# Gram blocks of four groups instead of eight in a DLRM tower kernel

## The chip, the cores and the metric

The kernel runs on one core of a Trainium2 chip. The metric is the device time of one execution in microseconds (us); the profile adds the span from the first to the last instruction and a record for each instruction of each engine: TensorE (PE, with its weight loads as PEld), VectorE (DVE), ScalarE (ACT), GpSimd (POOL), and the queues of DMA issues on SyncE (SPq), ScalarE (ACTq) and GpSimd (POOLq).

## The reference

For each of 2048 samples the model looks up one row of 128 numbers in each of 27 tables, takes the dot products of all pairs of the 27 rows, puts 16 dense features behind the 351 products, and runs three dense layers.

```
e = stack([tbl_f[ids[:, f]] for f in range(27)], axis=1)      # (2048, 27, 128)
dot = einsum('bnd,bmd->bnm', e, e)
z = dot[:, c, r]                     # r, c = tril_indices(27, k=-1): 351 pairs
h = concatenate([z, dense_ctx], axis=1)                       # (2048, 367)
h = maximum(h @ W_top1 + b_top1, 0)                           # 512
h = maximum(h @ W_top2 + b_top2, 0)                           # 256
y = h @ W_top3                                                # (2048, 1)
```

## The kernel before

The batch is cut into 8 chunks of 256 samples, and a chunk into two halves of 128. Rows reach SBUF in two ways.

**Gathers.** For 16 of the tables GpSimd issues indirect DMAs (L514), one for each table and half: four fill one of four `rows` buffers. TensorE turns the four into columns (`gather`, L546, "gather_ps"), and ScalarE copies the bank into `emb` (L691). The next DMAs into a `rows` buffer wait until TensorE has read it.

**Lookups.** The other 11 tables, of 1000 rows each, lie in SBUF as a high and a low part (`table_hi`, `table_lo`). VectorE makes one-hot matrices from the ids (L838), in a ring of 8 buffers. A *unit* is one buffer: TensorE multiplies it with two table rows per partition, high and low, four matmuls in all (`lookup_unit`, L561, "lookup_ps"). Four units make a table, and ScalarE copies its bank into `emb` (L702). There are 44 units in a chunk.

**Grams.** The dot products are matmuls of `emb` with itself. A *group* is four samples: two matmuls of 52 weight columns by 54 moving columns, one in each half of the array's columns, each of two samples. Only the blocks of one sample with itself are read later. `T_PER_BANK` groups fill one of two PSUM banks `gram_ps`; that is a *block* (`gram_bank`, L590), and ScalarE evicts it with one copy into `gram` (`copy_grams`, L333). The trace has two records for each of these fp32 matmuls. SyncE stores the grams of a half to DRAM when its last block is evicted (L348), and reads them back in the layout of the first layer, as `z` (L360). A block waits at its start until the block two before it is evicted (`gram_out`).

**Layers.** `z` is split into high and low (L717, L852); layer 1 is 36 matmuls (L607), layer 2 is 8 (L619), layer 3 is small (L628).

**Order.** TensorE, ScalarE and VectorE go through the same list, `half_order(c, h)`, one for each half chunk: each kind of work is spread over the unit interval by `spread`, where the n-th of N events stands at (n + 0.5) / N of its stretch, and the kinds are merged by position. In the first half of chunk c + 1's lookups (`h == 1`) the grams of the first half of chunk c are spread from 0.08 to 0.94, in the second half (`h == 0`) those of the second half from 0.08 to 0.64. Two chunks are unrolled in a loop of three turns. `last_order` is the end: the grams of chunk 7 with the last gathers, then the last layers. Each engine works its list strictly in order.

Of the kernel before, what the change touches and what calls it, by code (L numbers as in the profile page):

```python
# [68 lines left out]
SLOTS = [list(range(sum(SLOT_SIZES[:g]), sum(SLOT_SIZES[:g + 1]))) for g in range(len(SLOT_SIZES))]  # L69
N_GATHERS = HALVES * len(SLOTS)  # L70

T_PER_BANK = 8
N_GRAMS = LANE // T_PER_BANK
HALF_GRAMS = N_GRAMS // HALVES
GRAM_BANKS = 2
# [115 lines left out]
def dlrm_tower(nc, dense_t, ids, lookup_ids, tables, w1, b1, w2, b2, w3, y_out):  # L191
# [6 lines left out]
    with ExitStack() as ctx:  # L198
# [130 lines left out]
        def copy_grams(b):  # L329

            src = gram_ps[b % GRAM_BANKS][:, 0:T_PER_BANK * COLS].rearrange("m (t n s) -> m n s t", s=PER_TILE, n=FEATURES)
            h, t = b // HALF_GRAMS, b % HALF_GRAMS * T_PER_BANK
            nc.scalar.copy(gram[h][:, :, :, t:t + T_PER_BANK], src).then_inc(gram_out, 1)  # L333

# [197 lines left out]
        def _(pe):  # L532
# [44 lines left out]
            def gram_bank(c, p, b):  # L577
# [7 lines left out]
                pe.wait_ge(gram_out, c * N_GRAMS + b + 1)  # L585
                for t in range(T_PER_BANK):
                    for tile in range(TILES):
                        group = emb[p][:, (b * T_PER_BANK + t) * TILES + tile, :, :].rearrange("d f s -> d (f s)")
                        columns = slice(tile * TILE_COLS, tile * TILE_COLS + FIRST_COLS)
# [358 lines left out]
```

## Time and profile before

| | |
|---|---|
| median of 3 runs | 372.42 us (369.34 to 375.05) |
| the profiled execution | 370.95 us |
| its span | 369.1 us |
| mean granted clock of TensorE | 0.982 of full speed |
| PE busy, instructions | 338.1 us (92%), 4214 |
| PE weight loads busy | 315.4 us (85%) |
| DVE busy | 241.6 us (65%) |
| ACT busy | 150.7 us (41%) |
| POOL busy | 253.3 us (69%) |
| gram matmuls (L590), records | 62.3 us, 2048 |
| gram evictions (L333) | 33.3 us, 64 of 521 ns |

Busy time is the sum of the records of an engine. Matmuls overlap in TensorE's pipeline, so the durations of their records (0.28 us for a lookup matmul) are longer than the distance from one start to the next (0.12 us); what a piece of work costs TensorE is read from starts. A row of the timeline is start, duration, engine, line, operation, output and inputs, and how many alike are merged in it; in brackets stands idle time before it and what ended that.

### The profile page before, as it was taken

The page shows a single profiled execution, that of the slowest core. Times are in us where ns is not written, and L with a number is a line of the kernel's source. Part 1 is how long each engine was busy: PE and PEld are TensorE (multiplying, and loading weights), DVE is VectorE, ACT ScalarE, POOL GpSimd, SP SyncE. Part 2 cuts the span into 40 slices and gives each one's busy share as a digit, 9 for nine tenths or more (in the row PEclk, how much of TensorE's full clock was granted, in tenths as well). Part 3 has the DMA queues.
Part 4 walks back from the last instruction along what each step waited for, and adds up shares of the span by engine and source line. Part 5 has one row for each costly group of instructions (what it writes and reads, how often), then busy time and mean ns, then how long its engine had stood idle before and what let it go on. Part 6 is the DMA issues. An engine that isn't in the chain of part 4 may idle for free.

```text
span 369.1 us, 10450 instructions
## 1 busy us (share of the span) xinstructions
PE 338.1 (92%) x4214; PEld 315.4 (85%) x4214; DVE 241.6 (65%) x738; ACT 150.7 (41%) x310; POOL 253.3 (69%) x269
## 2 busy tenths in 40 slices
PE   0678699999989999999999999999999999997966
PEld 0567589999979999999989999999999999986855
DVE  4889799979854688538974588628883589621010
ACT  2435413444343434444344334444353434446332
POOL 5877777777777777777777777777777777773000
PEclk9988989999999999999999999999999999999989
DMA  7999922765285425653276324753186324634310
GB/s 178 245 260 245 296 74 56 173 128 140 69 190 107 123 58 146 132 117 98 53 193 140 96 67 121 154 128 93 52 210 129 96 64 133 143 82 100 53 39 0
DMA packets 69328, 45.97 MB, mean 125 GB/s; under 512 B 53499, under 2 KB 57843, under 8 KB 69281
## 3 DMA queue, kind: packets, MB, share of 16 engines
q1 hardware_dynamic: 59255, 27.82, 32.8%
q0 software_dynamic: 8384, 17.19, 18.2%
q8 instruction: 33, 0.54, 0.6%
q10 hardware_dynamic: 1642, 0.31, 0.4%
q14 instruction: 14, 0.11, 0.1%
HBM read 39.53 MB, written 5.76 MB: 123 GB/s over the span
## 4 chain that ended last, share of the span: by engine, by line
PE 61%; DMA 14%; POOL 10%; issue 5%; DVE 4%; ACT 2%; SPq 2%; ACTq 1%; POOLq 0%
PE lookup_ps L561 31%; PE gram_ps L590 11%; POOL rows L514 10%; PE layer_ps L607 7%; DMA emb<-tbl 6%; PE gather_ps L546 6%; PE layer_ps L619 5%; DMA rows<-tbl,index 3%; DVE one_hot L838 2%; DMA ids_all<-lookup_ids 2%; DVE table_lo L845 2%; DMA gram_dram<-gram 1%; SPq L360 1%; DMA z<-gram_dram 1%; PE layer_ps L628 1%
## 5 line engine op out<-in xcount | busy, mean ns | idle before, releaser
L514 POOL DMA_INDIRECT rows<-tbl,index x256 | 246.5, 963 | 78.5 <-issue 73.7
L838 DVE TENSOR_SCALAR one_hot<-ids_all,row_number 125x256 fp32r<-125x256 int32 x696 | 217.3, 380 | 80.0 <-PE lookup_ps L561 75.0
L561 PE MATMUL lookup_ps<-one_hot,table_hi 125*128 125x256 f32 x680 | 183.1, 304 | 19.8 <-DVE one_hot L838 19.8
L561 PE MATMUL lookup_ps<-one_hot,table_lo 125*128 125x256 f32 x680 | 169.4, 283 | 0.0
L561 PEld LDWEIGHTS lookup_ps<-one_hot,table_hi 125*128 125x128 f32 x680 | 130.8, 192 | 26.8 <-issue 20.4
L561 PEld LDWEIGHTS lookup_ps<-one_hot,table_lo 125*128 125x128 f32 x680 | 131.2, 193 | 0.2
L590 PE MATMUL gram_ps<-emb 128*52 128x54 f32 x2048 | 62.3, 215 | 2.0 <-ACT emb L691 1.2
L590 PEld LDWEIGHTS gram_ps<-emb 128*52 128x52 f32 x2048 | 54.7, 128 | 10.7 <-issue 3.7
L702 ACT ACTIVATE emb<-lookup_ps 128x256 f32<-128x256 f32 x85 | 35.5, 418 | 51.2 <-PE lookup_ps L561 40.3
L691 ACT ACTIVATE emb<-gather_ps 128x512 f32<-128x512 f32 x64 | 39.0, 610 | 40.2 <-PE gather_ps L546 40.0
L333 ACT COPY gram<-gram_ps 128x432 f32<-128x432 f32 x64 | 33.3, 521 | 51.3 <-PE gram_ps L590 49.5
L546 PE MATMUL gather_ps<-identity,rows 128*128 128x128 f32 x256 | 40.0, 280 | 2.4 <-DMA rows<-tbl,index 2.4
L546 PEld LDWEIGHTS gather_ps<-identity,rows 128*128 128x128 f32 x256 | 30.4, 144 | 3.4 <-DMA rows<-tbl,index 3.2
L607 PE MATMUL layer_ps<-z_hi,w_hi 128*128 128x256 f32 (+2 forms) x96 | 28.3, 295 | 2.1 <-DVE z_lo L852 2.1
L607 PE MATMUL layer_ps<-z_lo,w_hi 128*128 128x256 f32 (+2 forms) x96 | 28.2, 294 | 0.0
L607 PE MATMUL layer_ps<-z_hi,w_lo 128*128 128x256 f32 (+2 forms) x96 | 27.4, 286 | 0.0
L619 PE MATMUL layer_ps<-z,w_sb 128*128 128x256 f32 x84 | 20.5, 380 | 0.5 <-ACT z L740 0.5
L607 PEld LDWEIGHTS layer_ps<-z_hi,w_hi 128*128 128x128 f32 (+2 forms) x96 | 18.8, 196 | 2.4 <-issue 2.3
L607 PEld LDWEIGHTS layer_ps<-z_hi,w_lo 128*128 128x128 f32 (+2 forms) x96 | 19.2, 200 | 0.0
L607 PEld LDWEIGHTS layer_ps<-z_lo,w_hi 128*128 128x128 f32 (+2 forms) x96 | 19.0, 198 | 0.0
L740 ACT ACTIVATE z<-layer_ps,b_sb 128x256 f32<-128x256 f32 x21 | 9.1, 472 | 23.5 <-PE layer_ps L607 20.0
L793 ACT ACTIVATE table_hi<-emb 125x1024 fp32r<-125x1024 f32 x11 | 11.6, 1052 | 15.0 <-DMA emb<-tbl 15.0
(40 smaller groups left out, 105.8 us busy)
## 6 DMA issues: line engine op xcount, KB each, us to landing
ids_all<-lookup_ids SPq DMA_DIRECT2D x43, 256.0 KB
gram_dram<-gram SPq DMA_DIRECT2D x62, 87.8 KB
emb<-tbl SPq DMA_DIRECT2D x11, 448.0 KB
rows<-tbl,index POOLq DMA_INDIRECT x256
z<-gram_dram SPq DMA_DIRECT2D x14, 117.0 KB
ids_all<-lookup_ids SPq DMA_DIRECT2D x7, 128.0 KB
z<-gram_dram SPq DMA_DIRECT2D x7, 91.0 KB
emb<-w SPq DMA_DIRECT2D x3, 192.0 KB
```

Of the source, the lines that this page charges most:

```text
L333: nc.scalar.copy(gram[h][:, :, :, t:t + T_PER_BANK], src).then_inc(gram_out, 1)
L514: pool.indirect_dma_start(rows[g][:, j * DIM:(j + 1) * DIM], None, tables[f], bass.IndirectOffsetOnAxis(index[p][:, h, f:f + 1], 0)).then_ ...
L546: last = nc.tensor.transpose(gather_ps[k % GATHER_BANKS][:, j * P:(j + 1) * P], rows[g][:, j * DIM:(j + 1) * DIM], identity[:, :])
L561: last = nc.tensor.matmul(lookup_ps[lookup_bank(c, p, k)], table[:, k, row, :], one_hot[(units_before(c) + u) % UNIT_RING][:, r, :], start ...
L590: last = nc.tensor.matmul(gram_ps[b % GRAM_BANKS][columns, t * COLS:(t + 1) * COLS], group[:, 0:FIRST_COLS], group, start=True, stop=True)
L607: last = nc.tensor.matmul(layer_ps[bank][:, j * CHUNK:(j + 1) * CHUNK], w_half[0:K_ROWS[k], k, o * P:(o + 1) * P], z_half[0:K_ROWS[k], k, ...
L619: last = nc.tensor.matmul(layer_ps[o][:, 0:CHUNK], w2_sb[:, k, o * P:(o + 1) * P], to.h1[k], start=(k == 0), stop=(k == o1_tiles - 1))
L691: nc.scalar.activation(dst, src, ACT.Copy).then_inc(gather_out, 1)
L702: nc.scalar.activation(emb[p][:, :, len(GATHER) + k, :], src, ACT.Copy).then_inc(lookup_out, 1)
L740: last = nc.scalar.activation(to.h1[o], layer_ps[bank][:, j * CHUNK:(j + 1) * CHUNK], ACT.Relu, bias=b1_sb[:, o:o + 1])
L793: nc.scalar.activation(table_hi[:, k, :, :].rearrange("p r d -> p (r d)"), stage(k % STAGES), ACT.Copy).then_inc(table_hi_ready, 1)
L838: last = nc.vector.tensor_scalar(one_hot[(units_before(c) + u) % UNIT_RING][:, r, :], table_ids, row_number[0:LOOKUP_PARTS, row:row + 1], ...
```

## The change

A block of grams holds four groups instead of eight, so it is half as long: 8 gram matmuls instead of 16, and an eviction of 216 columns instead of 432. There are 8 blocks in a half chunk instead of 4 and 128 in the kernel instead of 64; banks, groups, stores and everything else stay. The place of a block in the order follows from its number, so the blocks also come to stand elsewhere among units and gathers.

```diff
-T_PER_BANK = 8
+T_PER_BANK = 4
 N_GRAMS = LANE // T_PER_BANK
 HALF_GRAMS = N_GRAMS // HALVES
 GRAM_BANKS = 2
```

First, TensorE in the second half of a chunk of the loop, from the middle of its grams on ("x16" is the number of matmuls in the block). Before:

```order
L590 MATMUL gram_ps<-emb 52x54 x16
L561 MATMUL lookup_ps<-one_hot,table_hi 128x256
L561 MATMUL lookup_ps<-one_hot,table_lo 128x256
L561 MATMUL lookup_ps<-one_hot,table_hi 128x256
L561 MATMUL lookup_ps<-one_hot,table_lo 128x256
L546 MATMUL gather_ps<-identity,rows 128x128 x4
L561 MATMUL lookup_ps<-one_hot,table_hi 128x256
L561 MATMUL lookup_ps<-one_hot,table_lo 128x256
L561 MATMUL lookup_ps<-one_hot,table_hi 128x256
L561 MATMUL lookup_ps<-one_hot,table_lo 128x256
L590 MATMUL gram_ps<-emb 52x54 x16
```

The same stretch now:

```order
L590 MATMUL gram_ps<-emb 52x54 x8
L561 MATMUL lookup_ps<-one_hot,table_hi 128x256
L561 MATMUL lookup_ps<-one_hot,table_lo 128x256
L561 MATMUL lookup_ps<-one_hot,table_hi 128x256
L561 MATMUL lookup_ps<-one_hot,table_lo 128x256
L590 MATMUL gram_ps<-emb 52x54 x8
L546 MATMUL gather_ps<-identity,rows 128x128 x4
L561 MATMUL lookup_ps<-one_hot,table_hi 128x256
L561 MATMUL lookup_ps<-one_hot,table_lo 128x256
L561 MATMUL lookup_ps<-one_hot,table_hi 128x256
L561 MATMUL lookup_ps<-one_hot,table_lo 128x256
L590 MATMUL gram_ps<-emb 52x54 x8
```

The first block is followed by one unit and a further half block, and that one stands right ahead of the gather. Over a chunk of the loop there were 8 blocks, 6 of them between lookups and 2 between a gather and a lookup; now there are 16, all of them with a lookup ahead, 11 with a lookup behind and 5 with a gather behind. In the two halves that run before the loop it is the same.

Second, ScalarE's list in the same half, ahead of layer 1 (L691 copies a gather, L702 a lookup, L717 splits z). Before:

```order
L691 ACTIVATE emb<-gather_ps 128x64x8
L333 COPY gram<-gram_ps 128x54x8
L702 ACTIVATE emb<-lookup_ps 128x128x2
L333 COPY gram<-gram_ps 128x54x8
L717 ACTIVATE z_hi<-z 128x256
```

And now:

```order
L333 COPY gram<-gram_ps 128x54x4
L691 ACTIVATE emb<-gather_ps 128x64x8
L333 COPY gram<-gram_ps 128x54x4
L702 ACTIVATE emb<-lookup_ps 128x128x2
L333 COPY gram<-gram_ps 128x54x4
L717 ACTIVATE z_hi<-z 128x256
L333 COPY gram<-gram_ps 128x54x4 x2
```

Twice as many copies of half the size stand among the others, and each gather copy now has a half block's copy on either side.

In `last_order` TensorE has the eight half blocks of the first half in two groups of four around a gather, and the eight of the second half in one row, where it had two and two, and four.

## Rows read from the trace of the kernel before

**Rows 1.** Windows of one chunk each: length, busy time and groups per engine, granted clock, DMA
```profile
141.34:182.70 41.36, 41.36 (x534) 39.09 (x534) 28.24 (x91) 17.31 (x37) 31.31 (x34) 1.00 0.49 115
279.55:320.89 41.34, 41.34 (x535) 39.07 (x534) 28.21 (x91) 17.33 (x38) 31.28 (x34) 1.00 0.47 117
```

**Rows 2.** Waits: who waited for whom, us in total, times, longest
```profile
DVE one_hot L838 <- PE lookup_ps L561: 75.0, 80, 4.2
...
PE gather_ps L546 <- DMA rows<-tbl,index: 2.4, 4, 1.0
```

**Rows 3.** GpSimd: the gathers' durations and times (tile view), and its waits
```profile
L514 POOL DMA_INDIRECT rows<-tbl,index x256: 938/944/1964, 7.8 to 335.5; - x128
...
POOL rows L514 <- issue: 73.7, 240, 0.8
```

**Rows 4.** Timeline around a gram block between lookups: start, duration, engine, line
```profile
251.81 0.28 PE L561 MATMUL lookup_ps<-one_hot,table_lo 125*128 125x256 f32 x1
...
252.02 0.85 PEld L590 LDWEIGHTS gram_ps<-emb 128*52 128x52 f32 x32
252.02 0.98 PE L590 MATMUL gram_ps<-emb 128*52 128x54 f32 x32
...
252.93 0.38 PE L561 MATMUL lookup_ps<-one_hot,table_hi 125*128 125x256 f32 x1
253.04 0.19 PEld L561 LDWEIGHTS lookup_ps<-one_hot,table_lo 125*128 125x128 f32 x1
253.15 0.28 PE L561 MATMUL lookup_ps<-one_hot,table_lo 125*128 125x256 f32 x1
...
255.75 0.28 PE L561 MATMUL lookup_ps<-one_hot,table_lo 125*128 125x256 f32 x1
```

**Rows 5.** TensorE's timeline: a gather between lookups, and a gather with a block behind
```profile
251.02 0.60 PE L546 MATMUL gather_ps<-identity,rows 128*128 128x128 f32 x4
...
251.57 0.28 PE L561 MATMUL lookup_ps<-one_hot,table_lo 125*128 125x256 f32 x1
...
255.87 0.60 PE L546 MATMUL gather_ps<-identity,rows 128*128 128x128 f32 x4
...
257.54 0.28 PE L561 MATMUL lookup_ps<-one_hot,table_lo 125*128 125x256 f32 x1
```

**Rows 6.** TensorE's timeline at the end: gram blocks and gathers of chunk 7
```profile
332.80 1.76 PE L590 MATMUL gram_ps<-emb 128*52 128x54 f32 x64 [0.83 <-issue]
334.49 0.66 PE L546 MATMUL gather_ps<-identity,rows 128*128 128x128 f32 x4
335.07 1.81 PE L590 MATMUL gram_ps<-emb 128*52 128x54 f32 x64
336.81 1.09 PE L546 MATMUL gather_ps<-identity,rows 128*128 128x128 f32 x8
338.25 0.65 PE L546 MATMUL gather_ps<-identity,rows 128*128 128x128 f32 x4 [0.35 <-DMA rows<-tbl,index]
340.11 3.42 PE L590 MATMUL gram_ps<-emb 128*52 128x54 f32 x128 [1.21 <-ACT emb L691]
```

**Rows 7.** TensorE's timeline at one of its waits for gathered rows
```profile
190.12 0.28 PE L561 MATMUL lookup_ps<-one_hot,table_lo 125*128 125x256 f32 x1
191.21 0.66 PE L546 MATMUL gather_ps<-identity,rows 128*128 128x128 f32 x4 [0.81 <-DMA rows<-tbl,index]
```

**Rows 8.** ScalarE's copies by form: busy us, mean ns, idle before
```profile
L691 ACT ACTIVATE emb<-gather_ps 128x512 f32<-128x512 f32 x64 | 39.0, 610 | 40.2 <-PE gather_ps L546 40.0
...
L333 ACT COPY gram<-gram_ps 128x432 f32<-128x432 f32 x64 | 33.3, 521 | 51.3 <-PE gram_ps L590 49.5 <-issue 1.8
...
L754 ACT ACTIVATE h_rest<-layer_ps 128x64 f32<-128x64 f32 x7 | 1.6, 224 | 1.9 <-PE layer_ps L628 1.9
```

**Rows 9.** ScalarE's timeline at the end: the last gather copy and the next eviction
```profile
339.47 0.59 ACT L691 ACTIVATE emb<-gather_ps 128x512 f32<-128x512 f32 x1
341.20 0.52 ACT L333 COPY gram<-gram_ps 128x432 f32<-128x432 f32 x1 [1.14 <-PE gram_ps L590]
```

## The prediction

> **What bounds the kernel now.** I read the windows of whole chunks first. One chunk of the steady loop takes 41.36 and 41.34 us, and TensorE is busy in all of it at the full granted clock, while VectorE (28.2), ScalarE (17.3) and GpSimd (31.3) are not [rows 1]. The waits by engine say the same: VectorE stands 75.0 us waiting for lookup matmuls to free a one-hot buffer, and TensorE's waits for gathered rows come to only 2.4 us in four places [rows 2]. One engine is close behind: GpSimd issues its 256 gathers at 0.944 us each, from 7.8 to 335.5 us, and nearly all its idle time is "issue", 73.7 us in 240 gaps of 0.31, so it runs almost without a real wait [rows 3]. That is 32 x 1.26 = 40.2 us a chunk against TensorE's 41.34. So the end is set by TensorE's instruction stream, start to start. Its busy time cannot price a change there, since ends are modelled; I read starts from the timeline.
>
> **What a gram block costs TensorE.** The reader is to see the starts around one block of 32 records (16 matmuls, two records each). Lookup matmuls are 0.118 us apart, (255.75 - 253.15) / 22. The last one before the block starts at 251.81, the block at 252.02, the next lookup at 252.93 and the one after at 253.15 [rows 4]. From 251.81 to 253.15 are 1.34 us where two lookup steps would be 0.236: the block costs 1.10. Four blocks in a row last 3.42 us and a single one 0.98, so one more block with no change of kind costs (3.42 - 0.98) / 3 = 0.81 [rows 4, 6]. The other 0.29 us is paid per visit, however long the block is: 0.09 going in, 0.20 coming out. After a gather it is the same: 255.87 to 257.54 is 1.67, less the 0.55 that a gather takes with its way back to lookups (251.02 to 251.57), 1.12, so 0.31 per visit [rows 5]. A block followed by a gather has cheaper exits: 332.80 to 334.49 is 1.69 for two blocks (own cost 1.62), 335.07 to 336.81 is 1.74; I take 0.09 out, so 0.18 per visit between a lookup and a gather [rows 6].
>
> The trace also shows why: inside the stream the weight load of the matmul at 253.15 starts at 253.04, ahead of it, but the block's first weight load starts with its first matmul, at 252.02 [rows 4]. The Trainium skill (TensorE: Matmul & The Clock Gate, "Step-by-step: what each phase is for") says that the queue pulls weight loads ahead of running matmuls and that one matmul's drain overlaps the next one's fill. By that rule taken across the border between blocks, cutting blocks in two is free and TensorE's part of the sum would be nothing; the trace disagrees at this border, by the 0.09 and 0.20 us.
>
> **The change part by part.** *Matmuls.* The number and shape of the gram matmuls stay; only the borders are new. Per chunk there were 8 visits, 6 between lookups and 2 after a gather: 6 x 0.29 + 2 x 0.31 = 2.36 us. There are now 16: by the order of instructions 11 end at a lookup and 5 at a gather (none follows one): 11 x 0.29 + 5 x 0.18 = 4.09. That is +1.73 us a chunk. Seven chunk periods hold such half chunks (chunks 0 to 6 of the grams), so **+12.1 us**, all on the bounding engine. Bounds of the price: nothing if the border hides when blocks are short; 8 x 0.31 x 7 = 17.4 us if all 56 new visits cost the full amount.
>
> *Stalls given back.* TensorE waited for gathered rows, 2.05 us of the 2.4 ahead of the tail [rows 2, 6]. Counted by starts each of those three is 0.16 longer than its row says: 190.12 to 191.21, less 0.118, is 0.97 for the 0.81 given [rows 7]. They go, because TensorE will be late by more than that by then while GpSimd keeps its 40.2 us a chunk: **-2.5 us**. GpSimd will begin to wait for freed rows, which costs nothing.
>
> *Evictions.* 64 more ScalarE copies, of half the size. By length, 64 columns take 0.224, 432 take 0.521 and 512 take 0.610 [rows 8], so 216 take about 0.345, between 0.335 and 0.36. ScalarE gets 8 x (2 x 0.345 - 0.521) = 1.35 us a chunk more on 17.3 of 41: hidden behind TensorE. If that cover went, it would be late in the second half chunk, a rival below. The wait of a block for the eviction two blocks before now reaches back half as far. Behind the waiting block stand all lookups, and ScalarE's own queue holds gather copies of 0.61 in the same order. In the loop a lookup unit (0.47) always lies between two blocks, so from the end of one block to the start of the block after next there are at least two units, a half block and borders, 0.94 + 0.41 + 0.5 = 1.85 us, against 0.28 to the start of the copy, 0.345 for it and at most one gather copy, 1.24. Nothing.
>
> *The tail.* The last eight half blocks follow each other with nothing between. A block pair takes 0.81 of TensorE; but the third block needs the first one's copy: 0.41 for the block, 0.28 until its copy starts (340.92, by the 0.81 above, to 341.20), 0.345, and 0.05 back (a copy ends at 340.06 and TensorE starts at 340.11) are 1.08 [rows 6, 9]. That is +0.27 three times, less 0.17 for the shorter last copy: +0.6. The eight ahead stand in two groups of four around a gather: one such wait each, 0.54, of which 0.35 falls into the idle time before the last gather [rows 6]: +0.2. Together **+0.8 us**; bounds 0 (the waits vanish) and 1.5.
>
> *What moves.* The first block of a half chunk comes about 0.8 us earlier and the last about 1 us later (0.035 and 0.054 of a 20.7 us half). The stores of a half follow its last copy on SyncE's queue, and the index prefetches behind them, but what they feed is due most of a chunk later. The reads of z stay. Cost nothing.
>
> The sum is 12.1 - 2.5 + 0.8 = **+10.4 us**. Against the profiled execution (370.95 us) that is 381.4; that execution is 1.5 us under the median of the three runs, 372.42, and against the median it is 382.8 us, 2.8% slower. What a measurement here can tell from no change is about 2%, 7.4 us (the three runs alone differ by 5.7).
>
> **Rivals.** (1) *The price is real: 76%.* 382.8 us, own range 378 to 387.
>
> (2) *The border is free for a short block, not slower: 12%.* TensorE's time in the loop is then unchanged, for the records are as many, and only the tail adds 0.8: 373.2 us, with 0 to 1.5 for the tail 372.4 to 373.9. The rule of the Trainium skill quoted above (TensorE: Matmul & The Clock Gate) leads here. Mechanism: the next lookup weights could be fetched while a short block still runs, so the 0.20 coming out is hidden; it decides for no change once less than three quarters of the border price is left (9.1 of 12.1 us, since 9.1 - 2.5 + 0.8 = 7.4). Against it: the gap is there both at blocks after lookups and after gathers, to 0.02 us alike [rows 4, 5], and even a gather of four matmuls leaves a trace: its return to lookups takes 0.20 for a step of 0.118.
>
> (3) *ScalarE turns into a wait: 9%.* In the second half chunk half blocks, gather copies, lookup copies and splits stand densely in ScalarE's queue; if a copy is 0.6 us late at three places a chunk, TensorE loses 0.6 x 3 x 7 = 12.6 more: about 395, or 388 for a third of it. Against it: the margin of 0.6 us above, and 57% idle time.
>
> (4) *Faster: 3%.* The finer spread would have to remove waits, and there are only 2.5 us of them before the tail: 370 at best with free borders. A fall by 2% has no source in the profile.
>
> **How the numbers follow.** The time is that of (1). The range is 375.5 to 389: it reaches half-way into partly hidden borders and takes in the 17.4 us bound with the mild end of (3), leaving out most of (2) and the far end of (3), about 18%. Slower by over 2% (over 379.9): most of (1) and all of (3), 0.66 + 0.09 = 0.75. Within 2%: the rest of (1), (2) and most of (4): 0.23. Faster: 0.02.
>
> **What would show it.** A steady chunk of about 43.1 us with TensorE still at 100%. A half block of 16 records between lookups: 0.69 to 0.70 us more than two lookup steps. No wait of TensorE for gathered rows before the tail, and GpSimd gaps over 0.31. Copies of 128x216 near 0.345 us, 128 of them. The prediction is wrong if the steady chunk stays near 41.3 (borders free, rival 2) or if TensorE shows waits on ScalarE's gram copies in the loop (rival 3).

## The result

The changed kernel takes 387.26 us (median of 10 runs, 385.08 to 389.93) against 371.03 us (10 runs, 368.06 to 375.05) before: a ratio of 1.0448, with a 95% interval of 1.041 to 1.0486. It is slower by 16.2 us, where 10.4 us and 382.8 us were forecast. The profiled execution took 385.41 us with a span of 383.6 us (369.1 before); the mean granted clock is 0.991.

The windows of two chunks of the loop, with the columns of [rows 1]:

```profile
248.85:292.71 43.86, 43.86 (x534) 40.10 (x533) 28.58 (x91) 18.48 (x46) 30.41 (x33) 1.00 0.45 108
292.71:336.57 43.86, 43.86 (x534) 40.10 (x533) 28.57 (x91) 18.47 (x46) 30.41 (x33) 1.00 0.46 109
```

A chunk takes 43.86 us instead of 41.34, with the same number of TensorE records and TensorE busy throughout. ScalarE has 1.2 us more work in it (18.48 against 17.3), and over half the time still free.

The waits that answer to [rows 2] and [rows 3] (who waited for whom, us in total, times, longest), and the tile view of the gathers (durations in ns, then the first and the last start):

```profile
DVE one_hot L838 <- PE lookup_ps L561: 90.8, 118, 4.2
POOL rows L514 <- issue: 88.8, 239, 3.4
```

```profile
L514 POOL DMA_INDIRECT rows<-tbl,index x256: 938/944/2256, 7.8 to 351.4; - x128
```

VectorE waits 15.8 us longer for TensorE. TensorE's waits for gathered rows before the tail are gone: its gathers have 0.4 us of idle time in the whole run, nearly all of it in the tail, where it ends at ScalarE. GpSimd now has gaps of up to 3.4 us, where the longest was 0.8, and its last gather starts at 351.4, 15.9 us later: it keeps TensorE's pace of 43.86 us a chunk, though the profile puts no name to those gaps. The copies are what they were taken for, by form (mean ns after the busy time):

```profile
L333 ACT COPY gram<-gram_ps 128x216 f32<-128x216 f32 x128 | 43.4, 340 | 70.6 <-PE gram_ps L590 55.0 <-issue 13.1
```

340 ns, for the 345 worked out from [rows 8]. TensorE's timeline over two half blocks answers to [rows 4] and [rows 5]:

```profile
281.39 0.28 PE L561 MATMUL lookup_ps<-one_hot,table_lo 125*128 125x256 f32 x1
281.59 0.60 PE L590 MATMUL gram_ps<-emb 128*52 128x54 f32 x16
282.12 0.66 PE L546 MATMUL gather_ps<-identity,rows 128*128 128x128 f32 x4
282.54 0.36 PE L561 MATMUL lookup_ps<-one_hot,table_hi 125*128 125x256 f32 x1
282.74 0.28 PE L561 MATMUL lookup_ps<-one_hot,table_lo 125*128 125x256 f32 x1
...
282.97 0.28 PE L561 MATMUL lookup_ps<-one_hot,table_lo 125*128 125x256 f32 x1
283.18 0.60 PE L590 MATMUL gram_ps<-emb 128*52 128x54 f32 x16
283.71 0.39 PE L561 MATMUL lookup_ps<-one_hot,table_hi 125*128 125x256 f32 x1
283.93 0.28 PE L561 MATMUL lookup_ps<-one_hot,table_lo 125*128 125x256 f32 x1
```

Between lookups (the last four rows) a half block takes 283.93 - 282.97 = 0.96 us less two lookup steps of 0.118, 0.72. A full one took 1.10. Sixteen records less make it only 0.38 shorter, 0.024 us each, and what is left over, 0.34, is paid by every visit between lookups. Ahead of a gather (the first five rows) the half block starts 0.20 after the lookup, the gather follows after 0.53, just as a lookup does, and the first lookup behind the gather comes after 0.42 us, where it was 0.35 after a gather without a block. From 281.39 to 282.74 are 1.35 us; with a gather alone it would be 0.118 + 0.55 = 0.67. So the block costs 0.68 there, almost as much as between lookups.

The tail answers to [rows 6] and [rows 9]. The weight loads of the last eight half blocks, in which the waits for evictions stand in brackets:

```profile
356.47 0.85 PEld L590 LDWEIGHTS gram_ps<-emb 128*52 128x52 f32 x32 [1.41 <-ACT emb L691]
...
357.56 0.85 PEld L590 LDWEIGHTS gram_ps<-emb 128*52 128x52 f32 x32 [0.24 <-ACT gram L333]
...
358.59 0.86 PEld L590 LDWEIGHTS gram_ps<-emb 128*52 128x52 f32 x32 [0.18 <-ACT gram L333]
```

Each pair of half blocks waits for the eviction of the pair before: 1.09 and 1.03 us from pair to pair, for 1.08 forecast. The last row of grams and what follows it on TensorE, before and now:

```profile
343.46 0.39 PE L607 MATMUL layer_ps<-z_hi,w_hi 128*128 128x256 f32 x1
```

```profile
348.64 2.06 PE L590 MATMUL gram_ps<-emb 128*52 128x54 f32 x64 [0.80 <-issue]
...
356.47 4.15 PE L590 MATMUL gram_ps<-emb 128*52 128x54 f32 x128 [1.17 <-ACT emb L691]
360.55 0.39 PE L607 MATMUL layer_ps<-z_hi,w_hi 128*128 128x256 f32 x1
```

The last row takes 4.08 us, where it took 3.35 (from 340.11), and the stretch from the first gram block of the end to that row takes 7.83, where it took 7.31: 1.25 us more in all.

In sum: layer 1 of the last loop turn starts at 336.57 instead of 320.73, 15.8 us later. That is 17.6 us of seven chunks, less the 2.5 of waits given back, and 0.7 more ahead of the first layer 1, which no run explains. The rest of the span is 1.4 us shorter, although its grams take 1.25 longer. Two things outweigh them. From the end of the grams to the last layer 1 it takes 11.36 us instead of 12.50: the last store of grams, from its issue on ScalarE's queue to the issue of the reads that wait for it, took 6.2 us (344.12 to 350.30) and takes 5.0 (361.03 to 366.00). Kernels with full blocks show long and short ones (5.8 in `singles_less`, 4.8 in `t8_pairs`), so whether this gain belongs to the change stays open. And the last layers ran at a mean granted clock of 0.87 before (the last 13.1 us) and of 1.00 now (the last 11.7 us), worth 1.5 us. That is no mark of the change: finer blocks have both values (0.87 in `t2`, 1.00 in `t4_pairs`). Without the clock the spans differ by about 16 us, near the 16.2 of the medians. For the experiments, one note on reading: executions of `pairs_ten` and `singles_ten` fall into two groups some 9 us apart, single ones of other kernels stand out as well, a ratio counts the faster ones alone, and the profiles of these two are of the slower group.

### The profile page after: what moved, and what is told of

Read it like the earlier page. It is cut to its first block, busy times and chain, and to the rows that moved or that the text cites. A ratio compares the mean times of both kernels' runs of the same rounds, so it can differ in the third digit from the quotient of the medians.

```text
span 383.6 us, 10514 instructions
## 1 busy us (share of the span) xinstructions
PE 352.9 (92%) x4214; PEld 319.6 (83%) x4214; DVE 243.2 (63%) x738; ACT 160.3 (42%) x374; POOL 253.7 (66%) x269
## 4 chain that ended last, share of the span: by engine, by line
PE 82%; DMA 8%; DVE 4%; ACT 3%; SPq 1%; issue 1%; ACTq 0%
PE lookup_ps L561 41%; PE gram_ps L590 17%; PE layer_ps L607 9%; PE gather_ps L546 8%; PE layer_ps L619 7%; DMA emb<-tbl 6%; DMA ids_all<-lookup_ids 2%; DVE one_hot L838 2%; DVE table_lo L845 2%; PE layer_ps L628 1%; SPq L382 1%; ACT table_hi L793 1%; ACT gram L333 1%; ACT emb L691 0%; ACT z_hi L717 0%
## 5 line engine op out<-in xcount | busy, mean ns | idle before, releaser
L561 PE MATMUL lookup_ps<-one_hot,table_hi 125*128 125x256 f32 x680 | 187.8, 308 | 21.7 <-DVE one_hot L838 21.7
L561 PEld LDWEIGHTS lookup_ps<-one_hot,table_hi 125*128 125x128 f32 x680 | 130.3, 192 | 29.9 <-issue 21.9
L590 PE MATMUL gram_ps<-emb 128*52 128x54 f32 x2048 | 74.9, 217 | 2.4 <-ACT emb L691 1.2
L590 PEld LDWEIGHTS gram_ps<-emb 128*52 128x52 f32 x2048 | 59.5, 127 | 18.7 <-ACT emb L691 1.4
L333 ACT COPY gram<-gram_ps 128x216 f32<-128x216 f32 x128 | 43.4, 340 | 70.6 <-PE gram_ps L590 55.0
L702 ACT ACTIVATE emb<-lookup_ps 128x256 f32<-128x256 f32 x85 | 35.2, 414 | 48.9 <-PE lookup_ps L561 39.7
L691 ACT ACTIVATE emb<-gather_ps 128x512 f32<-128x512 f32 x64 | 39.2, 612 | 27.4 <-PE gather_ps L546 26.7
L546 PE MATMUL gather_ps<-identity,rows 128*128 128x128 f32 x256 | 40.9, 283 | 0.4 <-ACT emb L691 0.3
L546 PEld LDWEIGHTS gather_ps<-identity,rows 128*128 128x128 f32 x256 | 28.4, 142 | 2.9 <-DMA rows<-tbl,index 0.8
L607 PE MATMUL layer_ps<-z_hi,w_hi 128*128 128x256 f32 (+2 forms) x96 | 27.4, 285 | 2.1 <-DVE z_lo L852 2.1
L607 PE MATMUL layer_ps<-z_lo,w_hi 128*128 128x256 f32 (+2 forms) x96 | 27.2, 283 | 0.0
```

Of the source, the lines that this page charges most:

```text
L546: last = nc.tensor.transpose(gather_ps[k % GATHER_BANKS][:, j * P:(j + 1) * P], rows[g][:, j * DIM:(j + 1) * DIM], identity[:, :])
L561: last = nc.tensor.matmul(lookup_ps[lookup_bank(c, p, k)], table[:, k, row, :], one_hot[(units_before(c) + u) % UNIT_RING][:, r, :], start ...
L590: last = nc.tensor.matmul(gram_ps[b % GRAM_BANKS][columns, t * COLS:(t + 1) * COLS], group[:, 0:FIRST_COLS], group, start=True, stop=True)
L607: last = nc.tensor.matmul(layer_ps[bank][:, j * CHUNK:(j + 1) * CHUNK], w_half[0:K_ROWS[k], k, o * P:(o + 1) * P], z_half[0:K_ROWS[k], k, ...
L691: nc.scalar.activation(dst, src, ACT.Copy).then_inc(gather_out, 1)
L702: nc.scalar.activation(emb[p][:, :, len(GATHER) + k, :], src, ACT.Copy).then_inc(lookup_out, 1)
```

## Experiments

The theory: TensorE pays a fixed price for each **visit**, going from lookups or gathers to gram matmuls and back, and there are 56 more of them. Rivals: the 64 additional evictions cost the time; the semaphore wait at a block's start does. A second theory comes from the profile before: GpSimd stands so close behind TensorE that visits saved would not show.

### Half blocks without more visits: t4_pairs

Blocks of four groups with an eviction each, but two always in a row, where a full block stood.

```diff
+TOGETHER = 2
+def bunched(events, first, end):
+    bunches = [events[n:n + TOGETHER] for n in range(0, len(events), TOGETHER)]
+    return [(at, event) for at, bunch in spread(bunches, first, end) for event in bunch]
...
-                      spread(grams_of(c, 0), GRAMS_FROM, GRAMS_TO[h]))
+                      bunched(grams_of(c, 0), GRAMS_FROM, GRAMS_TO[h]))
```

> Half blocks with an eviction each, as in the change, but always two in a row, at the places where the full blocks stood before. Theory 'visits' (TensorE pays some 0.31 us each time it goes from lookups or gathers to grams and back, whatever the length): 8 visits a chunk as before, one border between two half blocks (0.02 us) more in each; a steady chunk takes 41.5 us against 41.34 before and 43.86 with the change, and the ratio to before is 1.00 to 1.01. Rival 'evictions' (128 copies instead of 64, or the waits for them, cost the time): the chunk stays near 43.8 us and the ratio near 1.045.

Measured: 370.64 us, ratio 0.999 (0.9956 to 1.0024). Its window of a chunk:

```profile
239.46:280.80 41.34, 41.34 (x534) 39.07 (x533) 28.40 (x91) 18.40 (x46) 31.28 (x34) 1.00 0.47 116
```

ScalarE does all the copies of the change (18.40 us) and the chunk takes 41.34 us, as before. In the loop evictions cost nothing, and neither does the border between two half blocks in a row, for which 0.02 us was expected. The rival falls.

### More visits without more evictions: t8_two_visits

Full blocks and 64 evictions; each block's matmuls are issued in two parts at the places of the change.

```diff
-    return [("gram", c, h * HALF_GRAMS + b) for b in range(HALF_GRAMS)]
+    return [(what, c, h * HALF_GRAMS + b) for b in range(HALF_GRAMS) for what in ("first", "gram")]
...
-                pe.wait_ge(gram_out, c * N_GRAMS + b + 1)
-                for t in range(T_PER_BANK):
+                if part == 0:
+                    pe.wait_ge(gram_out, c * N_GRAMS + b + 1)
+                for t in range(part * T_PER_BANK // 2, (part + 1) * T_PER_BANK // 2):
```

> Full blocks of eight groups and one eviction each, as before, but each block's matmuls are issued in two visits of four groups, at the places where the half blocks of the change stand; the second visit has no wait of its own. Theory 'visits': 16 visits a chunk as in the change, a steady chunk of 43.8 us, ratio 1.04 to 1.045. Rival 'evictions': 41.5 us, ratio 1.00. Rival 'semaphore' (the entry gap comes from the wait at a block's start): the gap of 0.09 us ahead of the second visits is gone, about 43.2 us a chunk, ratio 1.03.

Measured: 387.09 us, ratio 1.0419 (1.0364 to 1.0473). The window of a chunk:

```profile
207.99:251.85 43.86, 43.86 (x535) 40.11 (x534) 28.72 (x91) 17.14 (x38) 30.43 (x33) 1.00 0.45 108
```

43.86 us, to the hundredth the chunk of the change, with the old evictions (17.14 us of ScalarE). The second visits have no semaphore wait, and all visits that start behind a lookup show the same 0.21 us. The time is in the visits, and no semaphore makes it.

### Twice as many once more: t2

`T_PER_BANK = 2`, 16 blocks in a half chunk.

> Blocks of two groups, 16 in a half chunk, cut once more in two. By the order a chunk has 25 visits (7 of the 32 blocks stand directly behind another one) against 16 with the change. Theory 'visits', 0.31 to 0.33 us each between lookups and 0.28 ahead of a gather: 43.86 + 3.1 = 46.9 us a chunk, 21 us more over the kernel than with the change, some 408 us, ratio 1.10. Rival 'evictions' by ScalarE's time (64 copies more at about 0.25 us, hidden): 43.9 us. More than 47.5 us a chunk would show waits for evictions on top.

Measured: 413.08 us, ratio 1.1121 (1.1063 to 1.1179). The window of a chunk:

```profile
218.04:264.85 46.81, 46.81 (x534) 41.31 (x533) 29.49 (x91) 20.25 (x62) 30.41 (x33) 1.00 0.42 101
```

46.81 us for 46.9 expected: the price per visit holds for 8, 16 and 25 visits. The whole kernel is 5 us above the 408 expected. Layer 1 of the last loop turn starts 21.9 us later than with the change (358.48 against 336.57), as counted; the rest of the span is 6.3 us longer. Of this 1.5 are the last layers at a mean granted clock of 0.87. The other 4.8 lie in the grams of the end, where quarter blocks in a row wait for evictions (0.14 to 0.30 us each time) and the last row ran at a mean granted clock of 0.75; the two are not told apart.

### Fewer visits: t8_pairs

Full blocks, two in a row: the edit of `t4_pairs` with `T_PER_BANK = 8`.

> The other way: full blocks, two in a row, so that a chunk has 4 visits instead of 8. Theory 'visits' alone: a chunk of 41.34 - 1.2 = 40.15 us for TensorE, 363 us in all, ratio 0.978. But GpSimd's gathers had no real wait before and need 40.2 us a chunk from 7.8 to 335.5 us, so the theory with GpSimd as second bound says: the end stays where the gathers end, 370 to 371 us, ratio 0.995 to 1.0, with TensorE waiting for gathered rows 5 to 8 us in all.

Measured: 371.13 us, ratio 0.9998 (0.9966 to 1.003). The window of a chunk, and TensorE's waits:

```profile
197.24:237.25 40.01, 40.01 (x535) 38.58 (x533) 28.20 (x92) 17.25 (x38) 30.33 (x32) 1.00 0.49 119
```

```profile
PE gather_ps L553 <- DMA rows<-tbl,index: 10.0, 6, 4.1
```

The chunk shrinks to 40.01 us, and TensorE gives it all back in waits for gathered rows: 10.0 us in six places, where 5 to 8 were expected, 4.1 of them at the last gather. GpSimd issued its last gather at 336.7 us, with no gap over 0.3, for 335.5 before. Both parts of the theory stand: the visits saved are real, and GpSimd holds the end.

### Taking GpSimd out of the way: the four "less" kernels

If so, all four forms must show their visits once GpSimd has less to do. One gathered table is left out from chunk 1 on (these kernels keep the rows of chunk 0 for it):

```diff
-                    for j, n in enumerate(SLOTS[g]):
+                    for j, n in enumerate(SLOTS[g][:3] if (g == 3 and c > 0) else SLOTS[g]):
```

(TensorE's wait for `rows_in` is counted to match.)

> The blocks as before, but from chunk 1 on one of the 16 gathered tables isn't gathered (its columns keep the rows of chunk 0), which takes 2 of 32 indirect DMAs a chunk from GpSimd and leaves it 37.7 us a chunk. TensorE issues the same matmuls. Theory (TensorE is the bound of the kernel before, GpSimd close behind): a chunk of 41.34 us still, only the 2.5 us of waits for gathered rows go: 368 us, ratio 0.992.

> The half blocks of the change with the same DMAs left out. Theory 'visits': 43.86 us a chunk, no wait there to lose: 386.5 us, ratio 1.04; against singles_less 17.6 us more, the whole price of 56 visits.

> Full blocks in pairs, 4 visits a chunk, with the same DMAs left out. Theory (the pairs' gain was hidden by GpSimd): TensorE is the bound again, with 41.34 - 1.2 = 40.15 us a chunk: 368 - 8.3 = 360 us, ratio 0.97. Rival (a visit saved is worth nothing, only a visit added costs): 368 us, ratio 0.992.

> All four full blocks of a half in one row, 2 visits a chunk, with the same DMAs left out. By visits alone 41.34 - 1.85 = 39.5 us a chunk, 355 us; but the third and fourth block of a row waited some 0.2 us each for the evictions two before in the loop of quads_ten, 0.8 us a chunk, so 40.2 to 40.3 us, 360 to 361, no better than pairs: ratio 0.97.

| kernel | visits a chunk | a chunk, us | median, us | ratio to before |
|---|---|---|---|---|
| halves_less | 16 | 43.86 | 386.66 | 1.0399 (1.0313 to 1.0485) |
| singles_less | 8 | 41.34 | 368.92 | 0.996 (0.9926 to 0.9993) |
| pairs_less | 4 | 40.0 to 40.1 | 362.21 | 0.9776 (0.9712 to 0.9841) |
| quads_less | 2 | 39.4 to 40.0 | 361.59 | 0.9756 (0.9688 to 0.9823) |

A window of `pairs_less`:

```profile
231.95:271.96 40.01, 40.01 (x534) 38.58 (x533) 28.25 (x92) 17.23 (x38) 28.61 (x30) 1.00 0.48 115
```

With the same DMAs left out everywhere, 8 visits more a chunk cost 17.2 us in the profiled spans (368.3 to 385.5), for 17.6 by the chunks. Four visits less give back 6.7 us in the medians and 8.1 in the profiled spans (368.3 to 360.2), for 9.0 by the chunks; 360 us were expected. Against the kernel before that is 2.2% faster, with an interval that ends at 0.984, so a gain, but not surely one of 2%. The chunk of 40.0 us that was worth nothing in `t8_pairs` now shows. The medians don't tell quads from pairs. The quads' chunks are shorter than the 40.2 expected: one without a wait for an eviction takes 39.36 us, and one in which a block of the row waits (0.14 to 0.18 us by its rows) takes 39.8 to 40.0.

### A version to beat both: pairs_ten, quads_ten, singles_ten

GpSimd gathers three more tables for chunk 0 than for the others. Looking up ten tables there instead of eight takes 4 of its 262 DMAs away.

```diff
-FIRST_LOOKUP = 8
+FIRST_LOOKUP = 10
```

> Full blocks in pairs (4 visits a chunk), and chunk 0 looks up 10 tables instead of 8, so that GpSimd gathers one extra table there instead of three: 4 indirect DMAs less at 1.25 us, and 8 units more for TensorE at 0.47. Theory with both bounds: the gathers end 5 us earlier, TensorE had 9.5 us of waits for gathered rows with pairs and gains 3.8 us of work, so the end comes 4 to 5 us earlier, about 366.5 us, ratio 0.985 to 0.99. Rival (GpSimd is no bound, the time of pairs is set elsewhere): ratio 1.00 to 1.01.

> The same with the blocks as before the change (8 visits a chunk): the control. TensorE is the bound as soon as GpSimd is ahead: + 3.8 us of units, - 2.5 us of waits for gathered rows, so 372 us, ratio 1.00 to 1.01. If it is as fast as the pairs, the visits saved are worth nothing there.

> The same with all four full blocks of a half in one row (2 visits a chunk). TensorE's chunk would be 41.34 - 1.85 = 39.5 us, below GpSimd's 40.2, so nothing more than the pairs: ratio 0.985 to 0.99. A wait of the third block for the eviction of the first would show as more than 3.4 us for four blocks; at the end of the kernel before, four in a row took 3.42.

Measured: `pairs_ten` 370.08 us, ratio 0.9986 (0.9945 to 1.0026); `quads_ten` 372.78 us, ratio 1.0057 (1.0007 to 1.0107); `singles_ten` 377.85 us (371.63 to 379.77, four runs), without a verdict. The 4 to 5 us didn't come. GpSimd's timeline of `pairs_ten`, in chunk 0, from an execution of 377.9 us:

```profile
52.73 11.69 POOL L521 DMA_INDIRECT rows<-tbl,index  x1 [1.50 <-PE gather_ps L553]
```

Two things stand there. With 40 units instead of 32 spread among the first gathers of chunk 0, GpSimd waits for TensorE to free rows, 7.6 us in all against 4.9 before; and one DMA issue, right after such a wait, lasts 11.69 us where the median is 0.94. In `quads_ten` one lasts 5.51 and in `singles_ten` one 10.64, at 48 to 55 us too. In the profiled execution of `quads_ten` (374.0 us) the 4 DMAs less are paid back by that issue and by waits of 7.9 us, for 4.9: the last gather starts at 338.0, for 335.5 before. An execution of `pairs_ten` near 370 us was not profiled, so what holds it there is not shown. What makes such an issue long stays open; it was seen in these three profiles and not tried apart, and a wait ahead is not enough, for `singles_less` waits up to 3.1 us for freed rows and has no issue over 2.0. None of these kernels beats the kernel before by more than the measurement can tell.

### Where the price of a visit comes from: t4_wide

The gram matmuls of the change have 52 weight columns and write one half of the partitions. This kernel gives them 128 weight columns and all partitions; it leaves out the right products, and only its timeline counts.

```diff
-                        columns = slice(tile * TILE_COLS, tile * TILE_COLS + FIRST_COLS)
-                        last = nc.tensor.matmul(gram_ps[b % GRAM_BANKS][columns, t * COLS:(t + 1) * COLS],
-                                                group[:, 0:FIRST_COLS], group, start=True, stop=True)
+                        flat = emb[p][:, :, :, :].rearrange("d t f s -> d (t f s)")
+                        at = max(((b * T_PER_BANK + t) * TILES + tile + 1) * COLS - P, 0)
+                        last = nc.tensor.matmul(gram_ps[b % GRAM_BANKS][:, t * COLS:(t + 1) * COLS],
+                                                flat[:, at:at + P], group, start=True, stop=True)
```

> The changed kernel with gram matmuls of 128 weight columns (the 54 of the group and those before it) that write all 128 partitions, instead of 52 columns in one half of the array's columns; it computes other products, so only its timeline is read. It asks where the two gaps of a visit come from. Theory 'narrow tile' (a matmul in a part of the array cannot have its weights loaded while a full one runs): the entry gap goes, the first gram matmul starts 0.12 us after the last lookup as gathers and layer 2 do, not 0.21. Rival 'kind' (fp32 after fp32r matmuls): the entry stays at 0.21. By either theory the way back keeps its 0.20 to 0.22 us at the second lookup matmul, which gathers have as well. The blocks themselves get longer with 128 weight columns.

It took 551.01 us (one run). Around one of its blocks, matmuls and weight loads:

```profile
303.11 0.28 PE L561 MATMUL lookup_ps<-one_hot,table_lo 125*128 125x256 f32 x1
303.11 1.87 PEld L591 LDWEIGHTS gram_ps<-emb 128*128 128x128 f32 x16
303.23 1.89 PE L591 MATMUL gram_ps<-emb 128*128 128x54 f32 x16
...
304.90 0.19 PEld L561 LDWEIGHTS lookup_ps<-one_hot,table_hi 125*128 125x128 f32 x1
304.93 0.37 PE L561 MATMUL lookup_ps<-one_hot,table_hi 125*128 125x256 f32 x1
...
305.13 0.28 PE L561 MATMUL lookup_ps<-one_hot,table_lo 125*128 125x256 f32 x1
```

The block's first weight load now starts 0.12 us ahead of its first matmul, and that one 0.12 us after the last lookup, in place of 0.21: the gap going in is gone, with the number formats on both sides unchanged. Going out, the weight loads keep their pace across the border: the last of the 16 starts at 303.11 + 1.87 - 0.19 = 304.79 and the lookup's at 304.90, 0.11 later, as inside the block (1.68 / 15). The narrow half block has 0.53 us for 16 records of 0.024 each, 0.15 too much. What stays is the 0.20 at the second lookup, which plain gathers leave too. So of the 0.34 us of a visit about 0.24 hang on the narrow form (0.09 ahead of the block, 0.15 within and behind it) and 0.09 to 0.10 on the change from these matmuls back to lookups.

The Trainium skill (TensorEngine Tiling (Array Packing), "Tiling Modes") says that changing the tiling mode, not just the tile, drains TensorE. The runs agree with it: matmuls in half of the columns pay at both borders, wide ones don't, and the matmuls of a block, which go to the two halves in turn, follow each other at 0.024 us. They don't prove it, for `t4_wide` changes the number of weight columns together with the tile, and which of the two makes the price was not tried apart. The narrow form is still right for the grams: a wide record takes 0.106 us (1.70 / 16) instead of 0.024.

## Why the prediction was right, and where its size was off

The direction, the bound and the mechanism came out. The time, 387.26 us, is 4.5 above the forecast and 0.3 above the own range of rival (1); the whole range, to 389, holds it because it took in the bound of 17.4 us for the new visits, which even fell short of the 17.6 measured. The half block cost 0.72 us, for 0.69 to 0.70, and the chunk took 43.86, for 43.1.

**What bounds the kernel:** right. The chunk is TensorE's stream of starts, in each of the windows shown; and GpSimd close behind it was right as well, which `t8_pairs` and the "less" kernels show.

**Matmuls, +12.1 us: too small.** 56 more visits cost 43.86 - 41.34 = 2.52 us a chunk, 17.6 over seven (`halves_less` against `singles_less`: 17.2 in the spans). Two parts of this term were mis-sized.

- The blocks ahead of a gather: 0.18 us a visit was taken, and 0.28 measured (0.68 less 0.40 for 16 records). The 0.09 for the way out came from [rows 6], by taking a block's own time out of 1.69 and 1.74 us; but nowhere in the loop before did a gather stand behind a block, and the gather's own way back to lookups, 0.07 us longer there, had no row. With 5 such visits a chunk that is 0.5 us a chunk, 3.5 of the 5.5 us missing. The upper bound of 17.4, which gave all new visits the full price, was the better guess: a half block ahead of a gather costs only 0.04 us less than one ahead of a lookup (0.68 and 0.72).
- The price between lookups: 0.29 was taken and 0.32 measured (0.72 less 0.40), which is most of the other 2 us. A block's own 0.81 us was the difference of four blocks in a row and one, which counts what lies between blocks at the end as part of them. The length per record from half and full blocks, 0.38 / 16, is 0.024, for the 0.0254 used; with it the price is the 0.34 of the section on the result.

**Stalls given back, -2.5 us:** right; there is no wait for gathered rows before the tail.

**Evictions, nothing:** right, by `t4_pairs`; 340 ns for 345.

**The tail, +0.8 us:** too small; the grams of the end take 1.25 us more. The last row costs 0.73, for 0.6. Up to it, 0.52 were lost and not 0.2: the 0.35 of idle time before the last gather did not take up the waits, it is still there and now ends at a copy of ScalarE. The shorter wait for the last store, for which the prediction had nothing and which may not belong to the change, hides 1.1 of the 1.25 in the profiled span.

**The rule weighed against the trace.** The border is not free, and the trace was to be believed over the rule of the Trainium skill on weight loads pulled ahead. `t4_wide` shows that both can be had: the loads are pulled ahead across the border when the grams are as wide as the rest.

**Rivals.** (2), a free border, fell with 43.86 us; (3), ScalarE as a wait, fell with `t4_pairs`. (4), faster, had no source, as said; `t8_pairs` shows that even the opposite change brings nothing while GpSimd holds the end.

## What to carry to other kernels

Count how often TensorE changes between kinds of matmul, and price each change from starts in the timeline before cutting a block finer: here 0.34 us a visit, as much as 14 records of a gram. When interleaving, gather the narrow matmuls into few long visits, as long as the PSUM banks let evictions keep up. And before counting on time saved on the bounding engine, look for the engine whose idle gaps are all short and "issue" (GpSimd here, 0.31 us each): it may be the next bound, and here it took back all of the 1.3 us a chunk.

## What was not expected of the hardware

- A gram matmul record with 52 weight columns follows the one before after 0.024 us on average, with 128 columns after 0.106, at the same 54 moving columns.
- Going from matmuls of 128 weight columns to those of 52 in half of the columns costs 0.09 us, and about 0.15 more is lost within and behind the block, at the full granted clock; with 128 columns in the block both are gone.
- One indirect DMA issue of GpSimd can last 5.5 to 11.7 us, where the median of 256 is 0.94; it was seen in three kernels, each time right after a wait of 1.5 to 2.4 us for freed rows, 48 to 55 us into the run, and its cause is open.
